# Cross-attention with four key groups: bf16 score stacks replaced by fp32 scores in 32-row groups

### What is the reference?

```python
q = heads(x @ to_q_w)
h_txt = sdpa(q, heads(ehs_txt @ to_k_w), heads(ehs_txt @ to_v_w))
h_obj = sdpa(q, heads(ehs_obj @ to_k_object_w), heads(ehs_obj @ to_v_object_w))
h_oth = sdpa(q, heads(ehs_oth @ to_k_others_w), heads(ehs_oth @ to_v_others_w))
h_ip = sdpa(q, heads(ehs_ip @ to_k_ip_w), heads(ehs_ip @ to_v_ip_w))
out = merge(h_txt) + merge(h_obj) + merge(h_oth) + merge(h_ip)
return out @ to_out_w + to_out_b + x
# sdpa: softmax(q k^T / 4) over the tokens of the group, times v
```

### What does the change do?

Queries are projected with the query tokens on the partitions, written into `q_pad`, two heads of 16 channels spread over two 32-column strips, and transposed. Scores, the turned scores too, are fp32 matmuls whose contraction is one strip of 32 rows: 16 rows of head channels, 4 rows of the groups' negated maxima against 4 rows that tell a token's group, and rows of zeros. The keys (`kx`) exist twice, once for each head of a strip, with the other head's channels multiplied by zero. A unit is 2 strips, 2 heads and 2 batches, 1,024 scores per partition; there are 5 units. The score phases of two units are issued interleaved, so that four successive matmuls use the four strips. The sums of the exponentials by group are matmuls with a 0/1 matrix, their inverses are spread to the token rows by another, and VectorE multiplies the exponentials by them before the value matmuls. There the padded values (`v_pad`) are the weights and the exponentials the moving side, so that the heads come out with their channels on the partitions. The output matmuls are plain fp32. The image tokens' values are placed by DMAs inside SBUF, and `wvs` and `wo` are issued straight behind the other loads. The diff is cut to its core; nearly all removed lines are left out.

```diff
...
+N_WARM = 38
 ID = 16
...
+STRIP = 32
+STRIPS = H // 2
...
+N_A = 128
+N_LEFT = B * N_TXT - N_A
+ROWS_B = TOK + B * N_IP
...
+UNITS = ((0, 1), (0, 0), (1, 1), (1, 0), (2, 0))
+UNITS_OF = ((0, 1), (2, 3), (4,))
+NU = len(UNITS)
+CHUNKS = (2, 1, 0)
+SCORED = (4, 0, 3, 2, 1)
+TURNED = (4, 2, 3, 0, 1)
+NORMED = (4, 2, 3, 0, 1)
+SLOTS = STRIPS * STRIP
+EB = 2 * B
+Q_B = STRIPS * STRIP
+Q_E = B * Q_B + HD
...
 CONST_AT = list(np.cumsum([0, 128 // ID, ID, B * N_SML, B, HD, 2]))
 N_CONST = CONST_AT[-1]
...
-        k_one = sb("k_one", [128, S])
-        k_last = sb("k_last", [128, S])
-        qst = sb("qst", [KS + MS, HP, ROW], BF16)
-        kst = sb("kst", [KS + MS, HP, ROW], BF16)
...
+        q_pad = sb("q_pad", [128, 2 * Q_E])
+        g_pad = sb("g_pad", [128, EB, 128])
+        half_of = sb("half_of", [128, 2])
+        spread_of = sb("spread_of", [128, EB, 128])
+        ind = [spread_of[:, 2, :], spread_of[:, 0, :]]
+        qs = [sb(f"qs{c}", [XC[c], EB, S]) for c in range(NC)]
+        qt = [sb(f"qt{c}", [128, EB, S]) for c in range(NC)]
+        kx = sb("kx", [128, 2, NC, B, S])
...
+        def strip_of(n, j, turned=False):
...
+            c, pair = UNITS[n]
+            first = (pair * 64 if c < 2 or not turned else 64) + j * STRIP
+            return slice(first, first + STRIP)
...
         @block.sync
         def _(sp):
...
             sp.dma_start(xq[0][:, :], xq_d[0:128]).then_inc(x_in[0], 16)
...
+            sp.dma_start(xq[1][:, :], xq_d[128:256]).then_inc(x_in[1], 16)
             sp.dma_start(cc[:, :], cc_d).then_inc(c_in, 16)
             for g in range(2):
...
+                sp.dma_start(wk[g][:, 0:KC * 128], wk_d[g][:, 0:KC * 128]).then_inc(w_k_half[g], 16)
+                sp.dma_start(wk[g][:, KC * 128:], wk_d[g][:, KC * 128:]).then_inc(w_k[g], 16)
             for g in range(2):
                 sp.dma_start(wks[:, g, :, :], wks_d[g]).then_inc(w_ks[g], 16)
...
+            for g in range(2):
                 sp.dma_start(wv[g][:, :, :], wv_d[g]).then_inc(w_v[g], 16)
...
+            for g in range(2):
+                sp.dma_start(wvs[:, g, :, :], wvs_d[g]).then_inc(w_vs[g], 16)
+            for c in range(2):
+                sp.dma_start(wo[:, c, :], wo_d[0:256].rearrange("(i c d) n -> c i d n", c=2, d=HD)[c]).then_inc(w_o, 16)
+            for b in range(B):
+                sp.dma_start(wo[b * 64:b * 64 + XC[2], 2, :], wo_d[256:C]).then_inc(w_o, 16)
+            sp.wait_ge(va_out, 2)
+            sp.dma_start(v_all[0:N_A - N_TXT, 1, :], v_a[N_TXT:N_A, :]).then_inc(v_in[1], 16)
+            sp.wait_ge(vb_out, 1)
+            for b in range(B):
+                sp.dma_start(v_all[N_TXT:N_BIG, b, :], v_b[TOK + b * N_IP:TOK + (b + 1) * N_IP, :]).then_inc(v_in[b], 16)
+            sp.dma_start(v_all[N_A - N_TXT:N_TXT, 1, :], v_b[0:N_LEFT, :]).then_inc(v_in[1], 16)
             sp.wait_ge(cleared, 1)
...
+            sp.wait_ge(small_out, 1)
+            for b in range(B):
...
+            def project_queries(k, b):
+                mm = nc.tensor.matmul(ps_o[:, b, 0:C], xq[k][:, b * S:(b + 1) * S], xq[k][:, T2:T2 + C],
+                                      start=(k == 0), stop=(k == 1))
+                if k == 1:
+                    mm.then_inc(q_done[b], 1)
...
+            def turn_queries(c):
+                for e in range(2):
+                    for b in range(B):
+                        n = e * B + b
+                        mm = nc.tensor.transpose(q_at[c][:, n * S:(n + 1) * S], padded_queries(e, b, c, XC[c]), ident[:, :])
+                mm.then_inc(turned, 1)
...
             def text_keys(c):
                 for k in range(KC):
+                    if k % 2 == 0:
+                        wait_for_weights(0, k, c)
                     nc.tensor.matmul(key_columns(c, 0, N_TXT), k_weights(0, k, c),
                                      cT[:, k, 0:B * N_TXT].rearrange("p (b t) -> p b t", b=B),
                                      start=(k == 0), stop=(k == KC - 1))
...
+            def values_a(steps):
+                for k in steps:
+                    mm = nc.tensor.matmul(ps_p[:, 1, 0:C], cT[:, k, 0:N_A], wv[0][:, k, :],
+                                          start=(k == 0), stop=(k == KC - 1))
+                if k == KC - 1:
+                    mm.then_inc(va_done, 1)
...
+            def values_b(steps):
+                for k in steps:
+                    nc.tensor.matmul(ps_p[0:N_LEFT, 0, 0:C], cT[:, k, N_A:B * N_TXT], wv[0][:, k, :],
+                                     start=(k == 0), stop=(k == KC - 1))
+                    for first in range(TOK, ROWS_B, TOK):
+                        rows = slice(first, min(first + TOK, ROWS_B))
+                        tokens = slice(B * N_TXT + rows.start - TOK, B * N_TXT + rows.stop - TOK)
+                        mm = nc.tensor.matmul(ps_p[rows, 0, 0:C], cT[:, k, tokens], wv[1][:, k, :],
+                                              start=(k == 0), stop=(k == KC - 1))
+                if k == KC - 1:
+                    mm.then_inc(vb_done, 1)
...
+            def score(n, j, e, b):
+                i = e * B + b
+                c = UNITS[n][0]
+                return nc.tensor.matmul(scores_at(n)[:, j, i * S:(i + 1) * S], qs[c][strip_of(n, j), i, :],
+                                        kx[strip_of(n, j), e, c, b, :], start=True, stop=True)
...
+            def turned_score(n, j, e, b):
+                i = e * B + b
+                c = UNITS[n][0]
+                rows = strip_of(n, j, turned=True)
+                return nc.tensor.matmul(turned_scores(n)[:, j, i * S:(i + 1) * S], kx[rows, e, c, b, :],
+                                        qt[c][rows, i, :], start=True, stop=True)
...
+            def scores_of_both(n, m):
...
+                for e in range(2):
+                    for b in range(B):
+                        for j in range(2):
+                            mm_n = score(n, j, e, b)
+                        for j in range(2):
+                            mm_m = score(m, j, e, b)
+                mm_n.then_inc(s_done, 1)
+                mm_m.then_inc(s_done, 1)
...
+            def turn_maxima(c):
+                for e in range(2):
+                    for b in range(B):
+                        i = e * B + b
+                        if c < 2:
+                            columns = padded_queries(e, b, c, 128)
+                        else:
+                            columns = q_pad[:, e * Q_E + b * Q_B + Q_B - 128:e * Q_E + b * Q_B + Q_B]
+                        mm = nc.tensor.transpose(maxima_at(c)[:, i * S:(i + 1) * S], columns, ident[:, :])
+                mm.then_inc(m_done, 1)
...
+            def sum_groups(c):
+                for i in range(EB):
+                    for j in range(2):
+                        for n in UNITS_OF[c]:
+                            mm = nc.tensor.matmul(sums_at(c)[strip_of(n, j), 0:S], sum_of[:, i, :], pT[:, n, j, i, :],
+                                                  start=(i == 0), stop=(i == EB - 1))
+                mm.then_inc(z_done, 1)
...
+            def spread_inverses(c):
+                for i in range(EB):
+                    for j in range(2):
+                        for n in UNITS_OF[c]:
+                            rows = strip_of(n, j)
+                            mm = nc.tensor.matmul(spread_at(n)[:, j, i * S:(i + 1) * S], spread_of[rows, i, :],
+                                                  rz[rows, c, :], start=True, stop=True)
+                            if i == EB - 1 and j == 1:
+                                mm.then_inc(z_spread, 1)
...
+            def heads_of(c, b):
+                for e in range(2):
+                    for strip in range(4):
+                        n, j = UNITS_OF[c][1 - strip // 2], strip % 2
+                        first = (4 * c + strip) * STRIP
+                        mm = nc.tensor.matmul(ps_s[strip * STRIP:(strip + 1) * STRIP, b, 0:S],
+                                              v_pad[:, b, e, first:first + STRIP], pT[:, n, j, e * B + b, :],
+                                              start=(e == 0), stop=(e == 1))
+                mm.then_inc(ot_done, 1)
...
+            def output(c, b):
+                mm = nc.tensor.matmul(outputs_of(b), oT[:, c, b, :], wo[:, c, :], start=False, stop=(c == 0))
+                if c == 0:
                     mm.then_inc(out_done, 1)
...
+            for k in (0, 2, 1):
...
+                    project_queries(k, b)
+            pe.wait_ge(ident_set, 1)
+            pe.wait_ge(g_set, 1)
+            turn_groups()
+            for b in range(B):
+                pe.wait_ge(q_out[b], 1)
+            turn_queries(0)
...
+            for c in range(NC):
...
+            pe.wait_ge(ind_out, 1)
...
+                mm = small_part(g, wks, ps_p[:, 1, :])
+                if g == 0:
+                    turn_queries(1)
...
+            turn_queries(2)
...
+            small_keys()
+            pe.wait_ge(w_v[0], 16)
+            values_a(range(1))
...
```

(214 more changed lines are left out.)

635 lines of the change are left out of this document (159 added, 476 removed).

### Where does the old version spend its time?

One profiled execution on the slowest core, in us unless ns is written; L12 is line 12 of the kernel. 1 busy time (PEld: TensorE's weight loads), 2 busy tenths in 40 slices (PEclk: granted clock), 3 DMA queues, 4 the chain that ended last, 5 costly groups with the idle time before them and its releaser, 6 DMA issues.

```text
span 69.5 us, 1083 instructions; the slowest of 8 cores (66.9 to 69.5 us)
## 1 busy us (share of the span) xinstructions
PE 52.6 (76%) x393; PEld 38.5 (55%) x393; DVE 28.1 (40%) x89; ACT 22.2 (32%) x45; POOL 20.1 (29%) x51
## 2 busy tenths in 40 slices
PE   4957992999599299600007999979999999999940
PEld 4946582996195055100005453468678888998710
DVE  4102186065008500000003830089947797688620
ACT  0700036000056402000000032664739899951300
POOL 6961702700000000000000130003756557647700
PEclk9999999999999999995555555599999999999998
DMA  0598999999999999999999991000000000000022
GB/s 0 133 270 212 357 333 289 304 312 336 360 233 161 161 187 270 175 128 132 191 243 142 220 248 63 26 11 5 9 0 0 0 0 0 9 0 0 0 94 94
DMA packets 4604, 9.92 MB, mean 143 GB/s; under 512 B 642, under 2 KB 3000, under 8 KB 4600
## 3 DMA queue, kind: packets, MB, share of 16 engines
q1 hardware_dynamic: 4264, 9.52, 58.7%
q10 hardware_dynamic: 336, 0.34, 2.0%
HBM read 7.45 MB, written 0.33 MB: 112 GB/s over the span
## 4 chain that ended last, share of the span: by engine, by line
PE 46%; DMA 39%; SPq 7%; DVE 2%; issue 2%; ACT 0%
DMA wks<-in_wks 21%; DMA kst<-kp 19%; PE ps_o L387 14%; PE ps_p L359 5%; PE ps_t L369 5%; PE ps_s L347 5%; PE ps_p L295 4%; PE ps_p L398 3%; SPq L258 3%; PE ps_p L375 3%; PE ps_t L308 2%; PE ps_o L347 1%; SPq L248 1%; PE ps_p L406 1%; PE ps_o L295 1%
## 5 line engine op out<-in xcount | busy, mean ns | idle before, releaser
L543 ACT ACTIVATE qst<-ps_p 32x512 bf16<-32x512 f32 x10 | 5.9, 589 | 17.6 <-PE ps_p L359 17.4
L613 DVE TENSOR_REDUCE nm<-ps_s 128x4 f32<-128x308 f32 (+1 forms) x16 | 5.7, 400 | 13.9 <-PE ps_s L347 13.9
L387 PE MATMUL ps_o<-vbd,pT 128*128 128x128 f32 x80 | 11.0, 282 | 0.4 <-DVE vbd L647 0.4
L750 POOL CAST mp<-nm 128x16 bf16<-128x16 f32 x9 | 1.8, 196 | 32.7 <-DVE nm L614 32.6
L387 PEld LDWEIGHTS ps_o<-vbd,pT 128*128 128x128 f32 x80 | 9.7, 191 | 1.1 <-issue 1.1
L347 PE MATMUL ps_s<-kst,qst 64*128 64x128 bf16 x32 | 3.8, 262 | 8.1 <-DMA kst<-kp 8.1
L347 PEld LDWEIGHTS ps_s<-kst,qst 64*128 64x128 bf16 x32 | 2.3, 113 | 9.4 <-issue 8.8
L759 POOL TENSOR_TENSOR oh<-og 128x128 f32<-128x128 f32 x9 | 4.7, 525 | 5.3 <-DVE og L631 5.2
L548 ACT ACTIVATE pT<-ps_t 128x512 f32<-128x512 f32 x10 | 6.0, 597 | 0.5
L329 PE MATMUL ps_o<-wv,cc 128*86 128x320 f32 (+1 forms) x16 | 4.7, 439 | 1.4 <-DMA wv<-in_wv 1.4
L359 PE MATMUL ps_p<-identb,mp 128*32 128x128 bf16 x40 | 4.4, 240 | 0.0
(11 more groups left out here) (86 smaller groups left out, 76.5 us busy)
## 6 DMA issues: line engine op xcount, KB each, us to landing
wk<-in_wk SPq DMA_DIRECT2D x2, 640.0 KB, 10.4
wks<-in_wks SPq DMA_DIRECT2D x2, 640.0 KB, 13.5
wv<-in_wv SPq DMA_DIRECT2D x2, 640.0 KB, 17.2
wvs<-in_wvs SPq DMA_DIRECT2D x2, 640.0 KB, 17.0
qst<-qp SPq DMA_DIRECT2D x6, 160.0 KB, 12.3
kst<-kp SPq DMA_DIRECT2D x6, 160.0 KB, 11.7
cc<-in_cc SPq DMA_DIRECT2D x1, 512.0 KB, 7.0
xn<-in_xn SPq DMA_DIRECT2D x1, 320.0 KB, 17.0
```

The lines of the kernel that those rows point to most:

```text
L387: mm = nc.tensor.matmul(ps_o[:, n % 2, j * OW:(j + 1) * OW], pT[:, n, j, :], vbd[:, b, :, h * HD:(h + 1) * HD], start=True, stop=True)
L543: nc.scalar.activation(queries_of(n, slice(KS, KS + MS)), ps_m.rearrange("p (x y q) -> p x y q", x=2, y=2), ACT.Copy).then_inc(mt_out, 1)
L613: nc.vector.tensor_reduce(nm[:, n, :, g:g + 1], src[:, :, k0:k1], AX_X, ALU.max, negate=True)
```

### How fast was the old version?

| | us |
|---|---|
| time, median of 2 runs (73.36 to 75.3) | 74.33 |
| time of the profiled execution | 71.48 |
| its span on the slowest core | 69.5 |
| busy: TensorE matmul | 52.6 |
| busy: VectorE | 28.1 |
| busy: ScalarE | 22.2 |
| busy: GpSimd | 20.1 |
| TensorE's share of the chain that ended last | 46% of the span |
| DMA's share of that chain | 39% of the span |
| bytes moved by DMA | 9.92 MB |

### Did it help?

The kernel now needs 25.0% less time.

| | before | after |
|---|---|---|
| time, median (range), us | 74.13 (72.29 to 75.3, 10 runs) | 55.14 (54.09 to 56.18, 11 runs) |
| ratio, 95% interval | | 0.750 (0.742 to 0.758) |
| spans of the cores in the profiled execution, us | 66.9 to 69.5 | 51.2 to 52.1, core 7: 54.1 |
| bytes moved by DMA, MB | 9.92 | 8.19 |

The change makes the kernel 19.0 us faster. The ratio is that of the fast executions; others are some per cent longer, so differences are also given by the lowest times: 72.29 us before and 54.09 us after are 18.2 us apart. In the profiled execution after, core 7 had its TensorE clock halved for some 3 us near 15 us; the readings of after are therefore taken from core 6, at full clock, with a span of 52.1 us, unless another core is named.

What follows compares the result with a forecast made beforehand. Bound by a chain: first scores 22.5 us, VectorE's maxima until 31.5, ScalarE's exponentials until 35.5, normalisation and output until 42.6; store 2.2 and hand-overs 3 give a 48 us span. Adding 4.8 gives about 53 us, between 48 and 60.

Steps and rivals of the forecast that it cites:

- a wait for the stacks: Between the end of the key work and the first scores: removing the stacked key copies saves about 14 us.
- The start of the scores: First scores wait for the first half of the value weights wv, put at 22.5 us, four behind wks.
- the sum from the first scores to the end of the last maxima: Five units at about 1.5 us each on VectorE, 7.5 us, plus 1 us of small copies, until about 31.5 us.
- The 200 small fp32 matmuls: TensorE's small matmuls cost about 6 us in 50 fours, most of them beside VectorE; one after another 24 us.
- That they run side by side: Matmuls of different 32-row groups must overlap on TensorE, as those of different 32-column groups do.
- The feared case of 78 us: Small matmuls run one after another at half clock: 48 us, some 25 more on the path; slower had chance 0.02.
- From the last maxima to the last exponential: Turned scores and exponentials of about 1.05 us on ScalarE, from about 31.5 us to near 35.5 us.
- from there to the end: After the exponentials: normalisation 1.6 and 2.5 us, heads to addition 3, store and end 2.2, hand-overs some 3.
- the allowance of 3 us for hand-overs: Some 3 us added to the chain for hand-overs, to reach a span of 48 us.
- all sums, inverses and spreading: After the exponentials: group sums, their inverses and spreading add 1.6 us.
- the two last divisions: After sums, inverses and spreading: two divisions of about 1.25 us each, 2.5 us.
- the distance of a median from the span of one profiled execution: Added to the 48 us span: the timed median was 4.8 us above the profiled span before.

### Why was the prediction right, and where it was wrong?

Forecast were 53 us, between 48 and 60; measured are 55.14 us.

**The main cause.** The kernel is faster mainly because it no longer copies score operands inside SBUF. The prediction named this: bf16 parts of queries and keys were stacked by 12 DMAs, the first scores could not begin before 37 us, and TensorE's clock fell meanwhile. With those copies left out, and with them the late issue of the weights behind them, the old kernel took 59.2 us against 72.85 us: 13.7 of the 19.0 us. The lowest times say the same: 58.8 against 71.6 us, 12.8 us, where the whole change is worth 18.2.

**How it works is wider than was said.** The prediction told it as a wait for the stacks. When the copies were still made, into tiles that nobody reads or waits for, the kernel took 72.0 us, only 0.8 us less. The second half of the weights of the small groups' values, issued behind ten copies, landed at 37.8 us and held TensorE in their place. It was issued at 24.4 us, where the kernel without the copies issues it at 7.0, and then moved beside the copies over busy DMA engines. Which of the two counts for more is open; shown is that it does not help to take away the wait for the copies and leave the copies in place.

**The other 5 us** go with less work on TensorE. Both at full clock, the old kernel without its copies has a span of 56.9 us with TensorE busy for 50.4, the new one 52.1 us with 44.9: 4.8 us of span against 5.5 us of work. The order differs too: the old kernel reaches its first scores at 27.9 us, behind all text and image values, and needs 29.0 us from there, the new one at 22.1 us with all but the first value step still to come, and needs 30.0 us. This share is read from busy times; no run takes the new arithmetic without the new order.

**The start of the scores**, forecast at 22.5 us and measured at 22.1, was right as a number but not for the reason given, which is luck. The prediction had them wait for the first half of the value weights. That landing is not in the chain of the unchanged kernel: from the landing of the key weights at 12.0 us the chain runs through TensorE's key work and query transposes, with three short copies by other engines. The two paths are close, though: in one core of another execution, with part of the later value work left out, the value weights landed at 20.9 us and did end a wait, of 0.3 us.

**The step that failed** is the sum from the first scores to the end of the last maxima: VectorE was to work there without a pause, 7.5 us of maxima and 1 us of copies, done at 31.5 us, 9.0 us behind the first scores. These terms add up to 8.5 us, so only 0.5 us was left for the first score phase, which took 1.2. The stretch took 12.5 us. VectorE's own work was sized with room to spare (7.2 us busy in that stretch), but it waited 5.3 us: its small copies and its last unit stand behind value matmuls, the sums of small values and a score phase on TensorE, which was busy 11.3 of the 12.5 us. With three quarters of the text and image value matmuls left out the stretch took 10.4 us, and the kernel 52.3 us, 2.3 us less by the lowest times.

**A term that was mis-sized.** The 200 small fp32 matmuls were to cost about 6 us. The 0.12 us that the forecast took for one is the time of one instruction, and an fp32 matmul is two. A phase of 32 instructions on four strips takes 1.0 to 1.2 us; score phases (5 of 1.1 us), sums (3.0), spreading (3.3) and heads (2.8) come to about 15 us. That they run side by side was right: with the strips one behind the other a score phase took 2.8 instead of 1.2 us, and a core at full clock 58.9 instead of 52.1 us. The feared case of 78 us would have needed that overlap to fail everywhere and the clock to stay low; with the overlap taken from the score phases alone, four of eight cores did fall to the lower clock for a time and took 64.5 to 66.0 us.

**The rest held.** From the last maxima to the last exponential 4.8 us were measured (4.0 forecast), from there to the end 12.7 us, against 12.3 forecast with the allowance of 3 us for hand-overs. Inside it the inverses were taken too short: all sums, inverses and spreading were put at 1.6 us, while one reciprocal of 128 elements alone takes 0.95 us. Without the whole normalisation the kernel took 53.3 us, only 1.9 us less (1.3 by the lowest times), because TensorE fell idle and then ran at half clock, which cost 1.6 us on the core that was read. At full clock the normalisation is worth some 3.3 us of the last stretch there; sums, inverses, spreading and the two last divisions had been put at 4.1 us.

**Two errors partly cancelled**, which is luck. The span is 52.1 us and not 48. The forecast then added 4.8 us, the distance of a median from the span of one profiled execution that was faster than it: that execution itself took 71.48 us, 2.0 us above its span of 69.5. In the kernel after the profiled execution took 55.93 us, 1.8 us above the 54.1 us of its slowest core. With 2.0 us in place of 4.8 the same sum would have said 50 us.

### What carries over to other kernels?

A DMA that rearranges operands inside SBUF costs more than its own landing: the weights behind it in the queue are issued later and share the DMA engines with it, so look at what stands behind it before taking away its wait alone. In a phase with two engines, add up each one's work from the rows, the work sorted in between included, and take the longer; an engine whose own work is well sized still ends late when it waits for small results of the other. Contractions of 32 rows or less are worth sorting so that successive matmuls use different strips.

### What did the runs show of the hardware?

- GpSimd can hold up VectorE: a VectorE copy of 128x512 fp32 from SBUF to SBUF stood for 9.26 us, from 13.1 us to 0.3 us behind the end of two GpSimd clearings of 4.36 us each; in the kernel before it takes 0.43 us. The Trainium skill, "SBUF — State Buffer", section "SBUF: two separate sides", states that GpSimd and a VectorE operation such as an fp32 copy inside SBUF share a port pair as an exclusive lock, which the one that starts first keeps for its whole instruction. The trace agrees with the lock: a GpSimd instruction was still running when the copy's record starts (11.97 to 13.5 us). With the order it agrees less plainly, as the copy came through only behind both clearings, which started after it.
- Four strips of 32 rows brought a factor of 2.4 over a phase of 32 fp32 instructions with 128 columns (2.8 us to 1.2 us), and 3.1 from one instruction to the next (four in 0.34 and in 0.11 us), not 4.
- A reciprocal of 128 elements per partition takes 0.95 us on VectorE, about 7 ns an element, where a multiplication of 1,024 takes 1.22 us, 1.2 ns an element.
- In the kernel with its strips one behind the other, TensorE was busy 4.0 of 4.0 us, and yet on four cores the clock fell to half. The windows of such a core:

```profile
36.00:40.00 4.00, 4.00 (x45) 4.00 (x43) 1.35 (x3) 2.05 (x2) 1.07 (x5) 0.72 0.59 150
40.00:44.00 4.00, 4.00 (x25) 2.89 (x25) 0.42 (x1) 1.51 (x2) 2.02 (x4) 0.50 0.01 4
```

  It stayed there until past 52 us, and that core's span was 66.0 us against 58.9 of one at full clock. Before the fall stood single-strip score phases, and a stretch in which TensorE was busy 3.4 of 4 us. Another core with the same program, and the same busy times up to there, kept the full clock; what parts the two was not tried.
